# An attention and mixture-of-experts kernel: another order of the work inside a step, and GpSimd held back to the PV products

## The chip, the cores and the metric

The kernel runs on one core of one Trainium2 chip. The metric is device time in microseconds (us), the median of three runs. All data are float32. The core's engines each run their own list of instructions in order, and wait for one another by semaphores (counters): TensorE (PE in the profile, with its weight loads as PEld), VectorE (DVE), ScalarE (ACT), GpSimd (POOL) and SyncE (SP, which only issues DMAs). A "bank" is one of the eight banks of PSUM, into which TensorE writes.

## The reference

Two layers, each a cross-attention and a mixture of experts, on x of 16 batches, 112 rows, 256 columns, with a context of 375 rows per batch:

```
x = x + attention(layernorm(x), ctx, ctx, tau, delta)   # 16 heads of 16
x = x + experts(layernorm(x))

def attention(q, k, v, tau, delta):
    qh, kh, vh = q @ Wq.T + bq, k @ Wk.T + bk, v @ Wv.T + bv     # split into heads
    scores = einsum('blhe,bshe->bhls', qh, kh) * tau + delta
    a = softmax(scores / sqrt(16))
    return einsum('bhls,bshd->blhd', a, vh) @ Wo.T + bo
```

Layer 0 has 64 experts with an inner width of 128, and a shared expert of 256. A sigmoid router picks the 4 best of 8 groups, and then 8 experts per row. Layer 1 has 8 experts with an inner width of 704, of which a softmax router picks 2. Each row's results are added up with the router's weights.

## The kernel before

**Stages.** Attention of layer 0, experts of layer 0, attention of layer 1, experts of layer 1. The change is nearly all in the two attentions. An attention runs in 16 steps, one per batch. A step has four quads (`NQ = 4`), each of four heads.

**A quad.** Its work is a chain over the engines:

1. `score_rows` (L627): TensorE multiplies queries and keys, rows of the output being queries. DVE takes the maximum of each row in two halves (`row_max`, L1047).
2. `max_T` (L635): TensorE transposes the four columns of maxima, ACT copies them out (`max_ev`, L1574), and a DMA by SP puts them beside the queries as one more row of the operand (`max_row`).
3. `scores_T` (L653): the scores again, transposed, with the maximum already subtracted by that extra row. ACT takes the exponential in two halves (L1567), which go to SBUF.
4. `pv` (L668): the exponentials times the values; a column of ones gives the softmax's sum. ACT copies the result out (`out_ev`, L1580).

`score_rows` and `scores_T` use TensorE in row tiles (four heads beside one another in the rows of the array), `pv` in column tiles. All other work uses the whole array.

**Jobs.** Between these, TensorE does jobs of neighbouring steps: `XT`, `Q`, `K0`, `K1` (normalised x transposed, queries, keys) for step n+2, `V01` and `V2` (values) for n+1, `OT`, `O2T`, `OP` (output projection) for n−1, then `XT2` (the second normalised x, transposed) and `LG` (router's logits) for n−1, and `RK` (ranks of the rows within their experts) for n−2. The tables `BETWEEN` and `BEHIND` say which quad they stand in. L556 is all transposes of x and o, L561 all projections, L575 is `OT`, L608 and L609 are `RK`.

**The order on TensorE in quad i** (`body`): score rows of quad i+2, maxima transposed of quad i+1, PV of quad i−1, the jobs "between", transposed scores of quad i, the jobs "behind". In layer 0 two multiplications that nobody reads (`idle`, L675) stand ahead of each step's second `scores_T`.

**GpSimd** (`body0`, `body1`). In each quad it first waits with `after_scores` until `scores_T` of the same quad is done (semaphore `scores_T_mm`). Behind this wait stand, in layer 0, the indirect DMAs (L1898) that write rows of an earlier step to the experts that they chose: one, three, two and two of them in quads 0 to 3. In layer 1 it issues eight indirect DMAs (L1912) that fetch the results of layer 0's experts, and two of L1898. In quad 1, behind its three DMAs, stands the second layer norm of step n−1. In layer 0 GpSimd does all of it (`normalise(1, …)`: L1854, L1856, L1868, giving `xn2`, in the trace `xn`). In layer 1 it does only the deviation (L1854, L1856), and DVE the normalisation (`LN2`, L1067). TensorE's job `XT2`, in quad 2, waits for it.

**DVE** has its order in the tables `WORK` (L1157 on): `MAX` is the second half of a row maximum, `OT`, `OP`, `RK` the reading of those jobs' banks, `MOM2` mean and variance for the second norm, `R0` to `R4` the router, `SLOT` and `W80`, `W81` the rows' places and weights, `C0` to `C3` the adding up of fetched results.

**Loops.** Steps 0, 1 and the last two are written out; between them an engine loops over pairs of steps (`Fori`; on DVE and ACT with more steps written out).

**End.** The experts of layer 1 add their tiles to `acc`, a tensor in the chip's memory, by indirect DMAs (L2064). When all have landed (`s_fin`), SP and ACT copy `acc` to the output (L543, L1830).

Of the kernel before, what the change touches and what calls it, by code (L numbers as in the profile page):

```python
# [61 lines left out]
ZEROS = 32  # L62

# [23 lines left out]
def build(nc, a, out):  # L87
# [12 lines left out]
    with ctx:  # L100
# [131 lines left out]
        acc = nc.dram_tensor("acc", [TB + P, D], F32, kind="Internal").ap()  # L232
# [30 lines left out]
        JOBS = ("OT", "O2T", "OP", "XT", "Q", "XT2", "K0", "LG", "K1", "V01", "V2", "RK")  # L263
# [13 lines left out]
        s_mt, s_mev, s_mx = sem("max_T_mm"), sem("max_T_ev"), [sem(f"max_row_in{u}") for u in range(2)]  # L277
# [11 lines left out]
        s_w8, s_acc, s_add, s_fin = sem("weights_in_rows"), sem("residual_out"), sem("tile_added"), sem("all_added")  # L289
# [17 lines left out]
        s_out = sem("out_done")  # L307
# [5 lines left out]
        def quarters(i):  # L313
# [12 lines left out]
        FIRST_JOBS = ((("K0", 0), ("V2", 0), ("K1", 0), ("XT", 0), ("Q", 0), ("XT", 1), ("V01", 0), ("K0", 1), ("K1", 1), ("ROW0", 0), ("Q", 1), ("BO", 0), ("ROW1", 0), ("MAX", 0), ("FILL", 8)),  # L326
                      (("UP3", 0), ("XT", 0), ("Q", 0), ("DOWN3", 0), ("ROW0", 0), ("XT", 1), ("Q", 1), ("ROW1", 0), ("MAX", 0), ("BO", 0)))
# [3 lines left out]
        OPENING_BETWEEN = (), (), (("XT", 2),), (("V2", 1),)  # L331
        OPENING_BEHIND = (), (("V01", 1),), (("K0", 2), ("Q", 2)), (("K1", 2),)
        ON_SIX = ("Q", "V01", "K0", "K1")

        SCORES_T = (4, 5, 0, 1)
# [6 lines left out]
        FILL_SCORES = (4, 6, 0, 0), (0, 0, 0, 0)  # L342

        IDLE_FOR = {"Q": 0, "K0": 7, "K1": 7}

        def jobs_of(l, b):

            if l and isinstance(b, int) and b == 0:
                return OPENING_BETWEEN, OPENING_BEHIND
            return BETWEEN, BEHIND  # L350

        def next_layer(l, j, b, r):

            return l == 0 and j in ("K0", "K1", "V01", "V2") and not in_layer(b, r)
# [5 lines left out]
        def bodies(eng, L, body, first, last, at_start=2, at_end=2):  # L360

            base = B * L.number
            first()
            for b in range(at_start):
                body(base + b, b, b % 2)
            with eng.Fori(0, (B - at_start - at_end) // 2) as i:
                body(i * 2 + (base + at_start), i * 2 + at_start, 0)
                body(i * 2 + (base + at_start + 1), i * 2 + (at_start + 1), 1)
            for b in range(B - at_end, B):
                body(base + b, b, b % 2)  # L370
            last()
# [10 lines left out]
        added = acc[0:TB, :].rearrange("(p r) d -> p (r d)", p=P)  # L382
        result = out.rearrange("b q d -> (b q) d").rearrange("(p r) d -> p (r d)", p=P)

# [4 lines left out]
        def _(sp):  # L389
# [6 lines left out]
            def key_rows(n, u):  # L396

                sp.wait_ge(ev["K0"], n + 1)
                hold(sp)
                sp.wait_ge(ev["K1"], n + 1)  # L400
                for j in range(QUAD):
                    sp.dma_start(kT4[ROW * j:ROW * j + DH, u], kf[j % 2 * 64:j % 2 * 64 + 64, j // 2, :]).then_inc(s_kin, 16)
# [6 lines left out]
            def max_row(n, u, i):  # L409

                sp.wait_ge(s_mev, n * NQ + (i + 1))
                sp.dma_start(qT4[MAXIMUM:P:ROW, u, i, :], mT[:, i % 2, :]).then_inc(s_mx[i % 2], 16)
# [16 lines left out]
            def stream(L):  # L429
# [3 lines left out]
                def body(n, b, u):  # L433
                    for i in range(NQ):
                        if i < NQ - 1:
                            max_row(n, u, i + 1)
# [1712 lines left out]
```

## Time and profile before

| what | value |
|---|---|
| median of 3 runs | 1313.51 us (1310.02 to 1314.06) |
| span of the profiled execution | 1311.0 us |
| TensorE busy | 1221.2 us, 93% |
| DVE busy | 829.9 us, 63% |
| GpSimd busy | 539.5 us, 41% |
| ACT busy | 495.5 us, 38% |
| clock granted to TensorE | 9 tenths in nearly all 40 slices, 7 in four, 6 in one |

The profile gives one execution. Its span lies 2.5 us under the median of the runs, inside their spread. TensorE's clock has two levels, 2.4 GHz (shown as 1.00) and 1.2 GHz (0.50). The busy times are modelled for TensorE, whose instructions overlap. So the time of a piece of its work is best read from start to start.

### The profile page before, as it was taken

The page shows a single profiled execution, that of the slowest core. Times are in us where ns is not written, and L with a number is a line of the kernel's source. Part 1 is how long each engine was busy: PE and PEld are TensorE (multiplying, and loading weights), DVE is VectorE, ACT ScalarE, POOL GpSimd, SP SyncE. Part 2 cuts the span into 40 slices and gives each one's busy share as a digit, 9 for nine tenths or more (in the row PEclk, how much of TensorE's full clock was granted, in tenths as well). Part 3 has the DMA queues.
Part 4 walks back from the last instruction along what each step waited for, and adds up shares of the span by engine and source line. Part 5 has one row for each costly group of instructions (what it writes and reads, how often), then busy time and mean ns, then how long its engine had stood idle before and what let it go on. Part 6 is the DMA issues. An engine that isn't in the chain of part 4 may idle for free. (4 is left out here: it accounts for less than half of the span.)

```text
span 1311.0 us, 40484 instructions
## 1 busy us (share of the span) xinstructions
PE 1221.2 (93%) x12894; PEld 949.1 (72%) x12895; DVE 829.9 (63%) x2657; ACT 495.5 (38%) x1255; POOL 539.5 (41%) x691
## 2 busy tenths in 40 slices
PE   5999999999977999999879999999999889999995
PEld 3666666666645988888556666666666889999995
DVE  3468777787767666666475777787865444444442
ACT  2454545454421434344224545554543121222121
POOL 1135656656473001100476676766522213333331
PEclk9999999999979999999979999999996999999998
DMA  4334444446545678865333333333324113354322
GB/s 113 104 118 145 133 148 137 144 134 203 152 136 184 200 203 235 262 187 160 105 87 91 99 104 101 93 101 97 87 56 181 54 38 101 100 161 115 101 35 81
DMA packets 115803, 166.65 MB, mean 127 GB/s; under 512 B 26480, under 2 KB 96768, under 8 KB 114672
## 3 DMA queue, kind: packets, MB, share of 16 engines
q0 software_dynamic: 22672, 58.41, 16.6%
q1 hardware_dynamic: 46496, 54.35, 14.3%
q10 hardware_dynamic: 46560, 52.98, 12.5%
q8 instruction: 36, 0.59, 0.2%
q14 instruction: 39, 0.32, 0.1%
HBM read 87.82 MB, written 63.49 MB: 115 GB/s over the span
## 5 line engine op out<-in xcount | busy, mean ns | idle before, releaser
L1047 DVE TENSOR_REDUCE mx<-banks 112x2 f32<-112x750 f32 x256 | 235.9, 936 | 93.1 <-PE banks L627 79.6
L1898 POOL DMA_INDIRECT xs_d<-xns,idx x160 | 155.6, 973 | 159.9 <-PE banks L653 113.9
L1567 ACT ACTIVATE shared_buf<-banks 125x672 f32<-125x672 f32 x256 | 173.1, 728 | 99.3 <-PE banks L653 98.2
L1912 POOL DMA_INDIRECT kept<-y_d,yidx x128 | 125.5, 980 | 115.4 <-issue 86.7
L919 PEld LDWEIGHTS banks<-xT,attn_buf 128*128 128x128 f32 x1364 | 158.7, 194 | 5.1 <-DVE xT L1433 3.6
L919 PE MATMUL banks<-xT,attn_buf 128*128 128x128 f32 x1364 | 159.0, 277 | 3.4 <-DVE xT L1433 3.4
L864 PE MATMUL banks<-xT,staged 128*128 128x128 f32 x1064 | 142.6, 277 | 7.1 <-DVE staged L1444 6.8
L864 PEld LDWEIGHTS banks<-xT,staged 128*128 128x128 f32 x1064 | 129.2, 192 | 11.9 <-DVE xT L1433 8.2
L653 PE MATMUL banks<-attn_buf 18*125 18x112 f32 x3072 | 121.5, 288 | 11.1 <-DVE mx L1047 6.4
L2064 POOL DMA_INDIRECT acc<-shared_buf,ids x31 | 57.9, 1866 | 166.9 <-ACT shared_buf L1798 127.4
L653 PEld LDWEIGHTS banks<-attn_buf 18*125 18x125 f32 x3072 | 98.7, 188 | 36.4 <-issue 18.0
L627 PE MATMUL banks<-attn_buf 17*112 17x375 f32 x1024 | 116.9, 526 | 3.1 <-ACT shared_buf L1567 2.4
L668 PE MATMUL banks<-shared_buf,vv 125*17 125x112 f32 x3072 | 115.6, 264 | 0.4 <-issue 0.4
L561 PE MATMUL banks<-attn_buf,wk 128*128 128x375 f32 x256 | 99.5, 511 | 12.7 <-DMA wv<-in_wv 10.3
L1574 ACT ACTIVATE mT<-banks 4x112 f32<-4x112 f32 x128 | 32.3, 253 | 204.2 <-PE banks L668 197.0
L561 PE MATMUL banks<-wv,attn_buf 128*125 128x256 f32 x384 | 102.6, 404 | 0.7 <-ACT qT L1603 0.7
L668 PEld LDWEIGHTS banks<-shared_buf,vv 125*17 125x17 f32 x3072 | 82.7, 97 | 5.4 <-issue 2.8
L927 PE MATMUL banks<-ringbuf,shared_buf 128*128 x372 | 85.4, 379 | 0.0
L561 PEld LDWEIGHTS banks<-wv,attn_buf 128*125 128x125 f32 x384 | 68.7, 192 | 18.6 <-issue 6.6
L1518 DVE TENSOR_TENSOR shared_buf<-sgate,banks 128x512 f32<-128x512 f32 x32 | 22.0, 687 | 94.4 <-ACT sgate L1789 94.4
L1754 ACT ACTIVATE sgate<-banks 128x128 f32<-128x128 f32 x133 | 36.9, 277 | 117.3 <-PE banks L864 117.3
L872 PE MATMUL banks<-ringbuf,shared_buf 128*128 x264 | 78.8, 380 | 0.0
(214 smaller groups left out, 1959.7 us busy)
## 6 DMA issues: line engine op xcount, KB each, us to landing
shared_buf<-xs_d SPq DMA_DIRECT2D x136, 128.0 KB, 2.4
y_d<-shared_buf ACTq DMA_DIRECT2D x132, 128.0 KB, 2.5
ringbuf<-in_we SPq DMA_DIRECT2D x6, 2176.0 KB, 8.2
ringbuf<-in_we POOLq DMA_DIRECT2D x32, 384.0 KB, 4.6
attn_buf<-attn_buf SPq DMA_DIRECT2D x128, 93.8 KB
attn_buf<-in_ctxT ACTq DMA_DIRECT2D x29, 375.0 KB
xs_d<-zrow ACTq DMA_DIRECT2D x16, 512.0 KB
y_d<-zrow ACTq DMA_DIRECT2D x16, 512.0 KB
```

The lines of the kernel that those rows point to most:

```text
L561: last = pe.matmul(dst, lhs(k), rhs(k), start=(k == 0), stop=(k == KD - 1))
L627: last = pe.matmul(bank[j][0:Q, 0:S], qT4[rows, u, i, :], kT4[rows, u, i, :], start=True, stop=True, tile_position=(ROW * j, 0))
L653: last = pe.matmul(bank[SCORES_T[j]][0:KT, t * Q:(t + 1) * Q], kT4[rows, u, i, t * KT:(t + 1) * KT], qT4[rows, u, i, :], start=True, stop= ...
L668: last = pe.matmul(M0[ROW * j:ROW * j + DV, 0:Q], vv[:, u, t, h * DV:(h + 1) * DV], pT[:, i % 2 * QUAD + j, t * Q:(t + 1) * Q], start=(t = ...
L864: last = pe.matmul(bank[u % 2][:, j * P:(j + 1) * P], staged0[:, u % 2, (k * 2 + j) * P:(k * 2 + j + 1) * P], xT[:, u % 2, k, :], start=(k ...
L872: pe.matmul(bank[6 + u % 2][:, 0:D], hT[:, u % 2, 0:P], ringbuf[:, bass.ds(col + 2 * L.up, D)], start=True, stop=True).then_inc(s_dn[0], 1)
L919: last = pe.matmul(dst, weights[:, k * 2 * L.I + c * P:k * 2 * L.I + (c + 1) * P], xT[:, u % 2, k, :], start=(k == 0), stop=(k == KD - 1))
L927: last = pe.matmul(bank[7][:, 0:D], hT[:, u % 2, c * P:(c + 1) * P], ringbuf[:, bass.ds(col + 2 * L.up + c * D, D)], start=(c == 0), stop= ...
L1047: dve.tensor_reduce(mx[:, i % 2, 2 * p:2 * p + 2], banks[0:Q, 2 * p:2 * p + 2, 0:S], AX.X, ALU.max).then_inc(s_max, 1)
L1567: act.activation(pT[:, slot:slot + 2, :], banks[0:KT, first_bank:first_bank + 2, 0:ST * Q], ACT.Exp, scale=0.25).then_inc(s_exp, 1)
L1898: pool.indirect_dma_start(xs_d[L.number], bass.IndirectOffsetOnAxis(ap=idx[:, b % 2, k:k + 1], axis=0), rows, None).then_inc(s_scat[b % 2] ...
L1912: pool.indirect_dma_start(yg[:, u, k, :], None, y_d, bass.IndirectOffsetOnAxis(ap=yidx[:, u, k:k + 1], axis=0)).then_inc(s_gat[u][k * 4 // ...
```

## The change

- **Order on TensorE.** In quad i: transposed scores of quad i, and directly behind them the score rows of quad i+3 (`AHEAD = 3`); then all of the quad's jobs in one block; then PV of quad i itself, and the maxima of quad i+3. The tables `FULL` (with opening and closing forms) replace `BETWEEN` and `BEHIND` and give each job a bank. `V01` becomes `V0` and `V1`.
- **Banks.** Score rows in banks 0 to 3, transposed scores in 4 to 7, PV in bank 0, maxima in bank 1. The jobs use banks 4 to 7, so each waits for the half of the exponentials that reads its bank.
- **`idle`** goes from the steps and from the opening of layer 0.
- **Loops** of the attentions: all 16 steps are written out on TensorE, DVE, ACT and SP.
- **DVE, ACT, SP.** `WORK` is dealt anew. In layer 1 `LN2` moves from quad 2 to the end of quad 1, and `MAX` moves ahead of `RK`, `R1`, `SLOT`. ACT does a quad's exponentials first and then copies. SP's `body` issues the DMAs in another order, keys in two halves.
- **GpSimd** waits for the PV products of the quad (`after_outputs`, `pv_mm`) where it waited for the transposed scores. In layer 1 `apply(0)` moves ahead of the last two fetches.
- **End.** `acc` is the output tensor itself, with 128 more rows that the host cuts off. The copy at the end goes.
- SP and DVE mask the counts that they take from the tables with 1023 before they wait on them.

```diff
-        BETWEEN = (("XT", 2),), (("O2T", -1),), (("RK", -2),), (("V2", 1),)
-        BEHIND = ((("Q", 2), ("OT", -1)), (("V01", 1), ("OP", -1)), (("K0", 2), ("XT2", -1)), (("K1", 2), ("LG", -1)))
+        FULL = ((("OT", -1, 4), ("V2", 1, 5), ("XT", 2, 6), ("V0", 1, 7)),
+                (("O2T", -1, 4), ("Q", 2, 5), ("OP", -1, 6), ("V1", 1, 7)),
+                (("K0", 2, 5), ("RK", -2, 4), ("XT2", -1, 6)),
+                (("K1", 2, 4), ("LG", -1, 5)))
...
                     for i in range(NQ):
-                        if i < 2:
-                            score_rows(n, u, i + 2)
-                        elif in_layer(b, 1):
-                            score_rows(n + 1, 1 - u, i - 2)
...
+                        ahead = quad_ahead(n, b, u, i)
+                        scores_T(n, u, i, b, taken)
+                        if ahead:
+                            score_rows(*ahead, (s_mev, n * NQ + (i + AHEAD)))
+                        taken = []
+                        for j, r, k in jobs_of(l, b)[i]:
+                            prev = closing.get(k, (s_max, n * (2 * NQ) + 2 * NQ)) if k < 4 else (s_exp, n * (2 * NQ) + (2 * i + (1 if k < 6 else 2)))
...
+                        pv(n, u, i, ahead)
+                        if ahead:
+                            max_T(ahead[0], ahead[2], MAX_BANK)
...
-                def scores_T(n, u, i, b):
...
-                    if isinstance(b, int) and b == 0:
-                        idle(FILL_SCORES[l][i], bank[SCORES_T[0]])
-                    elif l == 0 and i == 1:
-                        idle(2, bank[SCORES_T[0]])
...
                 else:
-                            (("R1", -2), ("R2", -2), ("MAX", 0), ("C2", 3), ("OP", -1)),
-                            (("MOM2", -1), ("RK", -2), ("MAX", 0), ("LN2", -1), ("C3", 3), ("MOM", 3)),
+                            (("MAX", 0), ("OP", -1), ("MOM2", -1), ("R1", -2), ("R2", -2), ("LN2", -1)),
+                            (("MAX", 0), ("RK", -2), ("C2", 3), ("C3", 3), ("MOM", 3)),
...
-                def after_scores(n, i):
-                    pool.wait_ge(s_st, n * NQ + (i + 1))
+                def after_outputs(n, i):
+                    pool.wait_ge(s_pv, n * NQ + (i + 1))
...
                 def body0(n, b):
...
-                    after_scores(n, 1)
+                    after_outputs(n, 1)
                     if in_layer(b, -3):
                         scatter(L, n - 3, b - 3, 3, 3)
                     if in_layer(b, -1):
                         normalise(1, n - 1, b - 1)
...
-            sp.wait_ge(s_fin, 1)
-            sp.dma_start(result[0:P // 2], added[0:P // 2]).then_inc(s_out, 16)
-            sp.wait_ge(s_out, 32)
```

The order on TensorE, steady steps of layer 0. First the kernel before, from the queries' projection of quad 0 to the score rows in quad 2 (L627 score rows, L635 maxima, L668 PV, L653 transposed scores, L561 with `wv` values):

```order
L561 MATMUL banks<-xnT,wq 128x112 x4
L575 MATMUL banks<-con,oT 112x128 x4
L627 MATMUL banks<-attn_buf 112x375 x4
L635 MATMUL banks<-con,mx 4x112
L668 MATMUL banks<-shared_buf,vv 17x112 x12
L556 MATMUL banks<-con,o 128x112 x2
L675 MATMUL banks<-con 128x128 x2
L653 MATMUL banks<-attn_buf 125x112 x12
L561 MATMUL banks<-wv,attn_buf 125x256 x4
L561 MATMUL banks<-wo,o2T 112x256 x2
L627 MATMUL banks<-attn_buf 112x375 x4
```

Then the changed kernel, from the transposed scores of quad 1 to `XT2` in quad 2 (L651 transposed scores, L633 score rows, L669 PV, L641 maxima, the last row is `XT2`):

```order
L651 MATMUL banks<-attn_buf 125x112 x12
L633 MATMUL banks<-attn_buf 112x375 x4
L565 MATMUL banks<-con,o 128x112 x2
L570 MATMUL banks<-xnT,wq 128x112 x4
L570 MATMUL banks<-wo,o2T 112x256 x2
L570 MATMUL banks<-wv,attn_buf 125x256 x2
L669 MATMUL banks<-shared_buf,vv 17x112 x12
L641 MATMUL banks<-con,mx 4x112
L651 MATMUL banks<-attn_buf 125x112 x12
L633 MATMUL banks<-attn_buf 112x375 x4
L570 MATMUL banks<-attn_buf,wk 128x375 x2
L616 MATMUL banks<-sel,con 112x64
L617 MATMUL banks<-sel,ones 128x64
L565 MATMUL banks<-con,xn 128x112 x2
```

In the first piece the array goes from row tiles (L627) to column tiles (L635, L668), to the whole array (L556), to row tiles (L653) and to the whole array again, between two groups of score rows. In the second the two row-tiled groups stand together, all jobs behind them, and PV behind the jobs.

GpSimd in quad 1 of a steady step of layer 0, before (L1898 the writes to the experts, L1854, L1856 and L1868 the second norm):

```order
L1898 DMA xs_d<-xns,idx 123008x256 [waits xn2_copied,scores_T_mm,slots_done] x2
L1898 DMA xs_d<-xns,idx 123008x256 x2
L1854 TENSOR_SCALAR veps<-mv 112x1 [waits var_x]
L1856 TENSOR_TENSOR rstd<-veps,con 112x1 [waits veps_x]
L1868 TENSOR_SCALAR xn<-resid,mv,rstd 112x256 [waits XT2_mm,xn2_copied,rstd_x]
```

And in the changed kernel, at the same place:

```order
L1860 DMA xs_d<-xns,idx 123008x256 [waits xn2_copied,pv_mm,slots_done] x2
L1860 DMA xs_d<-xns,idx 123008x256 x2
L1816 TENSOR_SCALAR veps<-mv 112x1 [waits var_x]
L1818 TENSOR_TENSOR rstd<-veps,con 112x1 [waits veps_x]
L1830 TENSOR_SCALAR xn<-resid,mv,rstd 112x256 [waits XT2_mm,xn2_copied,rstd_x]
```

The instructions are the same and in the same order. Only the semaphore at their head is another one. (Rows of one kind are counted together here: the first of the four is the one of quad 0, the other three are quad 1's.)

## Rows read from the trace of the kernel before

**Rows 1.** Windows of the two attentions: us, busy (x) by engine, PEclk, DMA share, GB/s.
```profile
38.80:371.00 332.20, 324.01 (x4454) 223.81 (x4456) 241.30 (x923) 165.50 (x399) 179.93 (x233) 1.00 0.47 145
679.00:1020.00 341.00, 326.87 (x4388) 222.39 (x4384) 246.11 (x682) 165.45 (x409) 194.02 (x272) 0.96 0.35 101
```

**Rows 2.** Waits of PE, 60 to 320 us: waited for: total, times, longest us.
```profile
PE banks L653 <- DVE mx L1047: 3.4, 9, 0.7
```

**Rows 3.** Waits of PE, 700 to 980 us (layer 1).
```profile
PE banks L556 <- POOL xn L1868: 7.6, 12, 1.5
```

**Rows 4.** Timeline of PE, one step of layer 0: start, length, what [idle before].
```profile
153.92 0.90 PE L627 MATMUL banks<-attn_buf 17*112 17x375 f32 x8
...
155.62 1.13 PE L561 MATMUL banks<-wv,attn_buf 128*125 128x256 f32 x4
156.68 0.92 PE L653 MATMUL banks<-attn_buf 18*125 18x112 f32 x24
157.53 1.53 PE L561 MATMUL banks<-attn_buf,wk 128*128 128x375 f32 x4
158.90 0.51 PE L561 MATMUL banks<-rw,xn2T 128*112 128x64 f32 x4
...
166.44 0.92 PE L653 MATMUL banks<-attn_buf 18*125 18x112 f32 x24
167.29 1.99 PE L561 MATMUL banks<-wv,attn_buf 128*125 128x256 f32 x8
169.12 1.03 PE L561 MATMUL banks<-wo,o2T 128*112 128x256 f32 x4
170.08 0.90 PE L627 MATMUL banks<-attn_buf 17*112 17x375 f32 x8
170.91 0.26 PE L635 MATMUL banks<-con,mx 112*4 112x112 f32 x1
...
175.22 0.90 PE L627 MATMUL banks<-attn_buf 17*112 17x375 f32 x8
```

**Rows 5.** Groups of PE's instructions by line, 100 to 300 us: the idle multiplications.
```profile
L675 PE MATMUL banks<-con 128*128 128x128 f32 x40 | 6.2, 278 | 0.0
```

**Rows 6.** Page, costliest groups: ACT's exponentials, mean ns of one half.
```profile
L1567 ACT ACTIVATE shared_buf<-banks 125x672 f32<-125x672 f32 x256 | 173.1, 728 | 99.3 <-PE banks L653 98.2
```

**Rows 7.** Timeline of GpSimd, quad 1 of the same step of layer 0.
```profile
168.26 0.94 POOL L1898 DMA_INDIRECT xs_d<-xns,idx  x1 [4.08 <-PE banks L653]
...
170.74 0.94 POOL L1898 DMA_INDIRECT xs_d<-xns,idx  x1 [0.30 <-issue]
171.86 0.23 POOL L1854 TENSOR_SCALAR veps<-mv 112x1 f32<-112x1 f32 x1 [0.18 <-DVE mv L1026]
...
172.86 1.31 POOL L1868 TENSOR_SCALAR xn<-resid,mv,rstd 112x256 f32<-112x256 f32 x1
```

**Rows 8.** Timeline of all engines, layer 1: second norm, then a quad's first fetch.
```profile
840.84 0.24 POOL L1854 TENSOR_SCALAR veps<-mv 112x1 f32<-112x1 f32 x1 [1.03 <-DVE mv L1026]
...
841.11 0.93 DVE L1047 TENSOR_REDUCE mx<-banks 112x2 f32<-112x750 f32 x1
...
841.99 0.41 DVE L1067 TENSOR_SCALAR xn<-resid,mv,rstd 112x256 f32 x1
...
845.70 0.92 PE L653 MATMUL banks<-attn_buf 18*125 18x112 f32 x24
...
846.94 1.06 POOL L1912 DMA_INDIRECT kept<-y_d,yidx  x1 [0.93 <-PE banks L653]
...
848.31 0.95 POOL L1912 DMA_INDIRECT kept<-y_d,yidx  x1 [0.30 <-issue]
```

**Rows 9.** Timeline of PE, layer 1: the two longest waits.
```profile
700.39 0.39 PE L556 MATMUL banks<-con,xn 112*128 112x112 f32 x2 [1.55 <-POOL xn L1868]
...
990.69 0.38 PE L556 MATMUL banks<-con,xn 112*128 112x112 f32 x2 [1.45 <-DVE xn L1067]
```

**Rows 10.** Windows just behind these waits; PEclk is third from the end.
```profile
701.80:705.00 3.20, 3.20 (x16) 2.58 (x19) 0.86 (x3) 2.02 (x4) 1.32 (x2) 0.50 0.46 120
991.90:995.00 3.10, 3.10 (x30) 2.20 (x30) 2.75 (x10) 0.40 (x2) 0.00 (x0) 0.50 0.03 5
999.00:1015.00 16.00, 15.59 (x154) 11.30 (x154) 8.47 (x32) 5.70 (x14) 3.75 (x7) 0.50 0.80 316
```

**Rows 11.** Timeline of all engines, the end.
```profile
1302.34 0.61 SPq L543 DMA_DIRECT2D out<-acc  x1
```

More of the change, by code:

```diff
@@ L260, in table_values, with counts @@
                 skip_runtime_bounds_check_because="the table holds rows and columns in range for any routing")[1]
-        JOBS = ("OT", "O2T", "OP", "XT", "Q", "XT2", "K0", "LG", "K1", "V01", "V2", "RK")
+        def counts(eng, row, first, count, top):
+            handle = {SP: nc.sync, DVE: nc.vector}[eng]
+            held = []
+            for k, v in enumerate(table_values(eng, row, first, count, top)):
+                register = count_registers[eng][k]
+                handle.reg_alu(register, v, COUNT_MASK, ALU.bitwise_and)
+                held.append(register)
+            return held
+        count_registers = {SP: [nc.sync.alloc_register(f"count{k}") for k in range(4)], DVE: [nc.vector.alloc_register(f"count{k}") for k in range(4)]}
+        JOBS = ("OT", "O2T", "OP", "XT", "Q", "XT2", "K0", "LG", "K1", "V0", "V1", "V2", "RK")
         mm = {j: sem(j + "_mm") for j in JOBS}
@@ L1184, in extra @@
                     else:
-                        job(j, n, b, u)
+                        job(j, n, b, u, bank[k] if k else None)
                 def bias():
@@ L1310, in weights_of_last @@
                     extra(("R4", "W80", "W81")[k], B - 1, B - 1, 1)
-                bodies(dve, L, body, first1 if l else first, last, 4, 4)
+                (first1 if l else first)()
+                bodies(dve, L, body, last)
                 return weights_of_last
@@ L1530, in columns @@
                     cols = table_values(DVE, 1, first, count, (L.ring - 1) * L.cols)
-                    return list(zip(cols, table_values(DVE, 2, first, count, L.E)))
+                    return list(zip(cols, counts(DVE, 2, first, count, L.E)))
                 dve.wait_ge(s_tabi, 2)
@@ L1689, in body @@
-                        between, behind = jobs_of(l, b)
-                        for j, r in between[i]:
+                        exp(n, i, 0)
+                        exp(n, i, 1)
+                        if i == 0 and l == 0:
+                            zero_outputs(b)
+                        elif i == 2:
+                            if in_layer(b, 3) or l == 0:
+                                load_ctx((b + 3) % B, 1 - u)
+                            if l == 0 and in_layer(b, 4):
+                                x_row(b, u)
+                        elif i == 3:
+                            zero_rows(b, u)
+                            if l == 0 and 1 <= b <= 9:
+                                layer1_in(b)
```

528 lines of the change are left out of this document (228 added, 300 removed), and 8 rows, old and new, of tables (FIRST_JOBS, WORK).

## Prediction

> **What bounds the kernel now.** I read the windows of the two attentions first. TensorE is busy for 324 of 332 us and for 327 of 341 us, all other engines for at most three quarters of it [rows 1]. So TensorE's own list is the time of a step, and I look for what lengthens or shortens that list. The waits say how little else there is: in layer 0 TensorE waited 3.4 us for row maxima in some 12 steps [rows 2], in layer 1 7.6 us for GpSimd's `xn` in 13 steps [rows 3]. The timeline gives the step: from the score rows at 153.92 to the same ones at 175.22 are 21.3 us [rows 4]. The window of layer 1 gives the same, 341/16 = 21.3. GpSimd is no bound by its busy time (180 to 194 us). But it is a link: TensorE's job `XT2` waits for the second norm, and that stands on GpSimd behind three DMAs.
>
> **The tiling switches.** TensorE is in row tiles for scores, in column tiles for PV (I count the small maxima with it, since they stand beside PV in both kernels) and whole for jobs. What does a switch cost? The eight instructions of two value projections take 167.29 to 169.12 = 1.83 us with a switch ahead and none behind. Four with a switch at both ends take 155.62 to 156.68 = 1.06 us. Four of the same size (`wo`) with a switch behind alone take 169.12 to 170.08 = 0.96 us [rows 4]. So the front end of a switch costs 1.06 − 0.96 = 0.10, an instruction (1.83 − 0.10)/8 = 0.216, the rear end 0.96 − 4 × 0.216 = 0.10: a switch is 0.2 us. There were five per quad; there will be three. 8 fewer per step give −1.5 us (between −1.0 and −2.0).
>
> **The idle multiplications** took 6.2 us in ten steps [rows 5], less where they overlap: −0.55 us per step of layer 0. **Waits for maxima:** with rows three quads ahead they go, −0.3 us per step in layer 0 (3.4/12). In layer 1 the waits for `xn` in `XT` go, −0.6 (7.6/13).
>
> **The jobs wait for exponentials.** They now stand behind transposed scores and score rows only, and use the banks that the exponentials read. Half of the exponentials takes 0.73 us [rows 6]. With a hand-over at either side of it, the score rows (170.08 to 170.91 = 0.83 us [rows 4]) cover most of it. A hand-over is between 0 and the 0.32 us at which GpSimd starts behind a score (845.70 + 0.92 to 846.94 [rows 8]). I take 0.19 each, the middle: 0.73 + 0.38 − 0.83 = 0.28 per quad, +1.1 per step (0 to 2.2).
>
> Without GpSimd's part a step would take 21.3 − 1.5 − 0.55 − 0.3 + 1.1 = 20.05 us in layer 0, and 21.3 − 1.5 − 0.6 + 1.1 = 20.3 in layer 1.
>
> **GpSimd's wait, layer 0.** The new wait is at the same index, but PV of quad 1 now stands at the end of the quad, behind its jobs. Behind the wait are three DMAs, then the norm, and for the norm waits `XT2`, the third job of quad 2. From the end of the products:
>
> - the first DMA started 168.26 − (166.44 + 0.92) = 0.90 us behind the product it waited for; from it to the end of `xn` were 172.86 + 1.31 − 168.26 = 5.9 us [rows 4, 7]. With 0.1 to hand over: 6.9 us.
> - TensorE needs, from PV's end to `XT2`: maxima 0.1, transposed scores 0.85, score rows 0.83, the wait of 0.28, `K0` 1.37 (157.53 to 158.90), `RK` some 0.45 as the logits beside it: 3.9 us [rows 4].
>
> So TensorE stands 3.0 us in each step that has this norm and three DMAs (b ≥ 3, 13 steps). Nothing hides it: behind `XT2` stand PV and all later scores on TensorE's own list. The steps become 23.05 us: 13 × (+1.75) + 3 × (−1.25) = **+19 us**. In the kernel before the same chain began at the quad's transposed scores, ahead of its jobs. `xn` was ready at 172.86 + 1.31 = 174.17 [rows 7], and `XT2` stands right ahead of the score rows of 175.22 [rows 4]: it was in time.
>
> **Layer 1.** Behind the wait stand three fetches at 1.3 us each (846.94 to 848.31), then the deviation, and 1.15 us from its start `LN2` on DVE with 0.41 us [rows 8]: 0.32 + 3.6 + 1.15 + 0.41 = 5.5 us. `XT2` would wait 1.7. But `LN2` now stands on DVE ahead of both halves of the next row maximum, 0.93 us each [rows 8]. So the second half ends at 7.4 and its maxima are due on TensorE at some 4.8 (3.9, `XT2` and PV): a wait of 2.7 in all. The step is 23.0 us: 12 × (+1.7) + 4 × (−1.0) = **+16 us**.
>
> **The end.** The copy is issued at 1302.34 and the span ends at 1311.0 [rows 11]: **−8.6 us**, since the adds into the tensor had to land before, too.
>
> **What I take at nothing.** The unrolled loops (no wait at a loop's turn is among TensorE's waits), the masks on SP and DVE, which wait anyway there, SP's new order (keys must only be there two quads on), the openings (idle work goes, more jobs come): −3 to +3 us together.
>
> Sum without the clock: 1311.0 + 19 + 16 − 8.6 = 1337.4 us.
>
> **The clock.** Behind waits of 1.55 and 1.45 us TensorE's granted clock stood at 0.50 (1.2 GHz) for 3.2 and 3.1 us [rows 9, 10]. That costs half of such a stretch, 1.6 us. A third one, near the end of layer 1, lasted 16 us. Waits of 0.3 to 0.7 us, as those of layer 0 [rows 2], left it at 1.00 over the whole window [rows 1]. The new waits are 2.7 and 3.0 us, twice what was enough before, and there is one in each step. I take 1.8 us for each of 25: **+45 us**. Bounds are 0, if it holds, and 3.2 us each (+80), if it stays low for two such stretches.
>
> The Trainium skill, "TensorE: Matmul & The Clock Gate", section "HAM oscillation — how this bites in real kernels", tells of a kernel that waited for a DMA at each tile and had a throttled stretch behind each wait, which cost half its length. That agrees with the half in rows 10. But its example's waits are 3 to 5 us, and mine lie at or below the lower end. By the example alone the clock would hold here, and the sum would be the 1337.4 us above. The two rows at 1.5 us speak against it, and I follow them; that it holds is the first rival.
>
> Forecast: 1337.4 + 45 = 1382 for the profiled execution. The median lies 2.5 us above it in the kernel before: **1385 us**, own range 1355 to 1420.
>
> **Rivals.**
>
> - *The clock holds.* The stalls come, but TensorE's clock falls at few of them: 1337 + 2.5 = 1340 us (1325 to 1355). For it: fourteen other steps of layer 1, some with waits of 0.6 us and more for `xn`, ran at full clock (0.96 over the window, rows 1). Against: the two long waits.
> - *The clock stays low.* A stretch at half speed makes the rest of the step late, and the next wait comes before it recovers: 25 × 3.2 = 80, 1420 us (up to 1500). For it: the stretch of 16 us. Against: the two others ended by themselves.
> - *GpSimd is in time, and the kernel is faster.* If the second norm came by the time that TensorE wants `XT2`, only the gains are left: 16 × (−1.25) + 16 × (−1.0) − 8.6 = −45, 1268 us; with a wait of half a microsecond in some steps 1278. It decides at a stall of 1.4 us per step (45/32), where kernel and change are even; below it the change wins. That needs GpSimd's chain at 5.3 us instead of 6.9, or TensorE's way to `XT2` longer by 1.6 us, as by a dear wait for exponentials, which would itself eat the gain. For it: the queue's 0.30 us between DMAs might shrink; against: the chain's pieces are all in one row each and are equal in each step.
> - *The wait changes nothing since its DMAs are late anyway.* Then GpSimd would be idle rarely. But it waited 4.08 us for exactly this product [rows 7], so the wait does set its start.
>
> **Chances.** Forecast (clock falls at most stalls) 0.55; clock holds 0.20; clock stays low 0.08; faster 0.11; something between, stalls half hidden, 1295 to 1325 us, 0.06, of it 0.03 within 0.3%. 0.3% (4 us) is about what a measurement of this kernel tells from no change. So faster 0.12, same 0.03, slower 0.85. The range 1328 to 1425 leaves out the faster side and the upper tail.
>
> **What the profile after would show.** Windows of the attentions: steps of some 25 us (23.05 and the clock) where they were 21.3, PE's granted clock below 1.00, near 0.9 in both. Waits of PE: a row "L565 <- POOL xn" with about 13 times 3 us in layer 0; in layer 1 about 1.7 us for DVE's `xn` and another for `mx`. GpSimd's first DMA of quad 1 released by PE's PV line. Right as to switches: the block without a stall (quads 3, 0 and 1 of a step) is shorter than before; the first three steps of layer 0 last about 20 us. The span ends within 3 us of the last add's landing, with no copy. Wrong would be: no wait of TensorE above 1 us in steady steps (then the third rival), or waits of 3 us with the clock at 1.00 (then the first), or steps without a norm that are not shorter than 21.3 us (then the switches are not the gain that I read).

## The result: 1453.6 us, slower by 10.7%

The changed kernel takes 1453.6 us (median of 4 runs, 1446.19 to 1464.69). The kernel before takes 1313.78 us. The ratio is 1.107, with a 95% interval of 1.103 to 1.111. (Runs more than 1.5% above the fastest of their kernel are left out of every comparison here; only two of e4's four are.) Slower was forecast, by 71 us; it became 140 us, and the time lies outside the range (1328 to 1425).

The windows of the changed kernel's trace. The first two are the steps of layer 0 without and with the second norm behind three DMAs, the third is the same kind of step in layer 1; the last four are short stretches behind waits, the last of them in layer 1 (columns as in [rows 1], the granted clock is third from the end):

```profile
33.80:92.80 59.00, 55.25 (x810) 36.91 (x810) 31.64 (x74) 31.05 (x73) 13.01 (x21) 0.94 0.38 107
92.80:395.90 303.10, 254.79 (x3103) 174.00 (x3102) 185.79 (x730) 124.92 (x298) 144.86 (x184) 0.85 0.43 122
780.60:1088.50 307.90, 276.41 (x3102) 189.04 (x3101) 186.78 (x506) 125.74 (x308) 159.62 (x221) 0.77 0.30 78
165.60:167.20 1.60, 1.60 (x54) 1.40 (x53) 0.00 (x0) 0.75 (x3) 0.04 (x1) 1.00 0.04 10
167.30:170.70 3.40, 3.40 (x12) 1.48 (x5) 1.97 (x4) 1.35 (x2) 3.01 (x5) 0.50 0.69 167
191.10:201.20 10.10, 8.84 (x80) 5.67 (x84) 4.05 (x19) 3.02 (x7) 5.84 (x8) 0.50 0.35 105
827.00:843.00 16.00, 16.00 (x132) 10.82 (x122) 10.56 (x33) 5.21 (x12) 7.84 (x11) 0.50 0.32 71
```

The first three steps last 19.7 us (59.0/3). The first three of the kernel before, which also lack some jobs, last 20.7 (from the queries' projection at 36.38 to the one at 98.47 us). The next eleven last 27.6 us each (303.1/11), those of layer 1 28.0 (307.9/11). In [rows 1] TensorE's clock was 1.00 and 0.96; now it is 0.85 and 0.77. The rows below show both halves of the loss: the wait, and what the clock does behind it. First TensorE's timeline in one step of layer 0 (start, length, what, [idle before]):

```profile
157.57 0.77 PE L669 MATMUL banks<-shared_buf,vv 125*17 125x112 f32 x24
158.16 0.36 PE L641 MATMUL banks<-con,mx 112*4 112x112 f32 x2
158.44 0.92 PE L651 MATMUL banks<-attn_buf 18*125 18x112 f32 x24
159.19 0.81 PE L633 MATMUL banks<-attn_buf 17*112 17x375 f32 x8
160.21 1.53 PE L570 MATMUL banks<-attn_buf,wk 128*128 128x375 f32 x4 [0.22 <-ACT shared_buf L1550]
...
165.17 0.38 PE L565 MATMUL banks<-con,xn 112*128 112x112 f32 x2 [3.05 <-POOL xn L1830]
165.49 0.77 PE L669 MATMUL banks<-shared_buf,vv 125*17 125x112 f32 x24
...
168.35 2.67 PE L570 MATMUL banks<-attn_buf,wk 128*128 128x375 f32 x4
```

And GpSimd in the same quad:

```profile
159.23 0.94 POOL L1860 DMA_INDIRECT xs_d<-xns,idx  x1 [5.47 <-PE banks L669]
160.47 0.94 POOL L1860 DMA_INDIRECT xs_d<-xns,idx  x1 [0.30 <-issue]
161.72 0.94 POOL L1860 DMA_INDIRECT xs_d<-xns,idx  x1 [0.30 <-issue]
162.69 0.26 POOL L1816 TENSOR_SCALAR veps<-mv 112x1 f32<-112x1 f32 x1
...
163.71 1.32 POOL L1830 TENSOR_SCALAR xn<-resid,mv,rstd 112x256 f32<-112x256 f32 x1
```

This is the chain of the prediction, piece by piece. PV ends at 158.34, the first of the three DMAs starts 0.89 us later, `xn` is done at 165.03, and `XT2` starts at 165.17. TensorE had been ready at 162.1 and stood for 3.05 us (forecast: 3.0). Behind it `K1` takes 2.67 us where `K0` took 1.53: the clock has halved. The same chain in [rows 7] began 0.90 us behind the *transposed scores*, and TensorE did not wait.

The waits of TensorE, from 92.8 to 395.9 us and then from 780.6 to 1088.5 us (total, times, longest). They answer to [rows 2] and [rows 3]. L633 with `attn_buf<-in_delta` is score rows that wait for the delta row, an operand that SP loads for each step:

```profile
PE banks L565 <- POOL xn L1830: 33.2, 11, 3.0
PE banks L633 <- DMA attn_buf<-in_delta: 7.1, 10, 1.3
...
PE banks L570 <- ACT shared_buf L1550: 2.4, 11, 0.2
```

```profile
PE banks L565 <- DVE xn L1051: 21.1, 11, 3.4
PE banks L669 <- DVE mx L1031: 4.7, 11, 0.5
```

In layer 1 that is 1.9 us a step for `xn` on average (1.73 to 1.76 in nine of the eleven steps; 1.7 was forecast) and 0.4 for the maxima.

The end answers to [rows 11]. The changed kernel's last add:

```profile
1450.31 1.59 POOL L2027 DMA_INDIRECT out<-shared_buf,ids  x1 [5.54 <-ACT shared_buf L1762]
```

It starts 12.5 us ahead of the span's end (1462.8), with no copy behind it. Such an add lands 3.9 us after its issue (median on the page), so 8.6 us are left behind it, where the prediction had at most 3. In the kernel before, with the copy, it was 12.5 us as well:

```profile
1298.47 1.58 POOL L2064 DMA_INDIRECT acc<-shared_buf,ids  x1 [5.54 <-ACT shared_buf L1798]
```

### The profile page after: what moved, and what is told of

Same layout as the page of the kernel before. It is cut to its first block, busy times and chain, and to the rows that moved or that the text cites. A ratio compares the mean times of both kernels' runs of the same rounds, so it can differ in the third digit from the quotient of the medians.

```text
span 1462.8 us, 38776 instructions
## 1 busy us (share of the span) xinstructions
PE 1290.4 (88%) x12798; PEld 994.3 (68%) x12799; DVE 838.0 (57%) x2657; ACT 514.0 (35%) x1287; POOL 536.4 (37%) x691
## 4 chain that ended last, share of the span: by engine, by line
PE 37%; POOL 5%; issue 5%; DVE 4%; ACT 1%; DMA 0%; DVEq 0%; POOLq 0%; ACTq 0%; SPq 0%
PE banks L903 11%; PE banks L570 7%; PE banks L911 5%; POOL kept L1874 3%; PE banks L651 3%; PE banks L669 3%; PE banks L633 2%; DVE mx L1031 2%; PE banks L848 1%; PE banks L584 1%; PE banks L836 1%; PE banks L641 1%; POOL xs_d L1860 1%; PE banks L856 1%; ACT shared_buf L1550 1%
## 5 line engine op out<-in xcount | busy, mean ns | idle before, releaser
L570 PE MATMUL banks<-attn_buf,wk 128*128 128x375 f32 x256 | 132.2, 652 | 16.7 <-DMA wv<-in_wv 8.8
L651 PE MATMUL banks<-attn_buf 18*125 18x112 f32 x3072 | 139.9, 319 | 1.0 <-issue 1.0
L633 PE MATMUL banks<-attn_buf 17*112 17x375 f32 x1024 | 128.9, 577 | 11.9 <-DMA attn_buf<-in_delta 7.4
L651 PEld LDWEIGHTS banks<-attn_buf 18*125 18x125 f32 x3072 | 114.1, 216 | 32.2 <-issue 31.4
L669 PE MATMUL banks<-shared_buf,vv 125*17 125x112 f32 x3072 | 118.6, 297 | 8.2 <-DVE mx L1031 7.8
L570 PEld LDWEIGHTS banks<-attn_buf,wk 128*128 128x128 f32 x256 | 56.5, 244 | 88.9 <-ACT shared_buf L1550 52.2
L2027 POOL DMA_INDIRECT out<-shared_buf,ids x31 | 53.8, 1737 | 171.0 <-ACT shared_buf L1762 128.1
L570 PE MATMUL banks<-wv,attn_buf 128*125 128x256 f32 x384 | 111.4, 420 | 1.3 <-ACT qT L1586 0.7
L669 PEld LDWEIGHTS banks<-shared_buf,vv 125*17 125x17 f32 x3072 | 79.3, 109 | 42.9 <-issue 35.7
L565 PE MATMUL banks<-con,xn 112*128 112x112 f32 x128 | 27.2, 299 | 70.1 <-POOL xn L1830 42.2
L570 PEld LDWEIGHTS banks<-wv,attn_buf 128*125 128x125 f32 x384 | 76.0, 212 | 14.3 <-issue 1.9
L1416 DVE COPY xT<-banks 128x256 f32<-128x256 f32 x166 | 70.1, 422 | 14.6 <-DVE yidx_all L1390 6.2
```

Of the source, the lines that this page charges most:

```text
L570: last = pe.matmul(dst, lhs(k), rhs(k), start=(k == 0), stop=(k == KD - 1))
L633: last = pe.matmul(bank[j][0:Q, 0:S], qT4[rows, u, i, :], kT4[rows, u, i, :], start=True, stop=True, tile_position=(ROW * j, 0))
L651: last = pe.matmul(bank[ROWS_T + j][0:KT, t * Q:(t + 1) * Q], kT4[rows, u, i, t * KT:(t + 1) * KT], qT4[rows, u, i, :], start=True, stop=T ...
L669: last = pe.matmul(bank[OUT_BANK][ROW * j:ROW * j + DV, 0:Q], vv[:, u, t, h * DV:(h + 1) * DV], pT[:, i % 2 * QUAD + j, t * Q:(t + 1) * Q] ...
```

## The experiments

Each ran in turn with the kernel before on one chip; where two experiments are compared below, they may have run on different chips, on which the kernel before took 1311.5 to 1314.6 us. Medians are given, and ratios to the kernel before with their 95% interval.

| run | us | ratio |
|---|---|---|
| changed kernel | 1453.6 | 1.107 (1.103 to 1.111) |
| e1: GpSimd waits for scores again | 1313.3 | 0.9995 (0.998 to 1.001) |
| e2: norm ahead of the DMAs | 1305.6 | 0.995 (0.992 to 0.998) |
| e3: idle work in the stall | 1390.4 | 1.057 (1.054 to 1.060) |
| e4: delta row first | 1441.9 and 1452.5 | none given |
| e5: before, GpSimd waits for PV | 1559.8 | 1.189 (1.182 to 1.196) |
| e6: before, no copy at the end | 1313.8 | 0.999 (0.996 to 1.002) |
| e7: e2 and e4 | 1316.4 | 1.003 (0.999 to 1.006) |
| e8: before, loops written out | 1308.4 | 0.996 (0.993 to 0.998) |
| e9: two DMAs ahead of the norm | 1380.7 | 1.052 (1.045 to 1.058) |
| e10: one DMA ahead | 1325.7 | 1.011 (1.004 to 1.018) |
| e11: e2, zeros early | 1291.9 | 0.983 (0.977 to 0.990) |
| e12: e11, GpSimd waits for scores | 1285.9 | 0.981 (0.974 to 0.988) |
| e13: changed kernel, zeros early | 1449.4 | 1.105 (1.100 to 1.110) |
| e14: e13, idle work in the stall | 1372.1 | 1.045 (1.041 to 1.049) |

### e1: the wait undone

```diff
                 def after_outputs(n, i):
-                    pool.wait_ge(s_pv, n * NQ + (i + 1))
+                    pool.wait_ge(s_st, n * NQ + (i + 1))
```

> The changed kernel with one part undone: GpSimd waits for the transposed scores of the quad again, not for its PV products. Theory A (GpSimd's late start holds up the second norm, TensorE stands before XT2, and its clock falls behind each wait): the waits of 3 us go, steps of 20 to 20.5 us in both layers, clock near 1.00, 1270 to 1290 us. Rival B (the new order on TensorE itself loses the time, by its waits for exponentials and for the delta row): still over 1380 us, steps over 24 us.

Measured: 1313.3 us. This one line carries the whole loss of 140 us, so rival B is out. But the rest of the change did not bring the 45 us that I had counted either (36 in the steps, 8.6 at the end): it is even, and 23 us above the range. Layer 1's steps are mostly 20.5 to 21.1 us, layer 0's go mostly from 20.8 to 23.3. TensorE waits 15.6 us in ten places for the delta row. So something else is late in layer 0, and it was hidden behind the stalls.

### e2: the norm ahead of the DMAs, the wait for PV kept

```diff
-                    if in_layer(b, -3):
-                        scatter(L, n - 3, b - 3, 3, 3)
                     if in_layer(b, -1):
                         normalise(1, n - 1, b - 1)
+                    if in_layer(b, -3):
+                        scatter(L, n - 3, b - 3, 3, 3)
```

(The same in layer 1 with `gather` and `deviation`.)

> The changed kernel, GpSimd still waiting for the PV products, but in quad 1 the second norm (layer 1: its deviation) ahead of the three indirect DMAs. Theory A says that the three DMAs between the wait and the norm, 3.6 us, make the stall: the norm is ready 0.9 + 2.3 + 0.1 = 3.3 us behind PV, before XT2 is reached at 3.9, so no wait for it in layer 0, and the same in layer 1 (0.32 + 1.15 + 0.4 = 1.9 us); 1270 to 1310 us. Rival C (any wait for PV delays GpSimd's whole list of a step, so that it becomes the bound): GpSimd late elsewhere, over 1380 us.

Measured: 1305.6 us, inside the range. GpSimd still waits for PV, and the 140 us are gone all the same. So the wait is dear only together with the three DMAs between it and the norm: taking away either one (e1, e2) takes the loss away. Rival C is out. Layer 1's steps are mostly 20.1 to 20.2 us, where 20.3 was forecast for a step without GpSimd's part. Here is what was left in layer 0, the waits of TensorE from 90 to 305 us, and then the longest one for keys (`attn_buf<-attn_buf`):

```profile
PE banks L633 <- DMA attn_buf<-in_delta: 7.0, 7, 1.6
```

```profile
317.42 0.98 PE L633 MATMUL banks<-attn_buf 17*112 17x375 f32 x4 [5.98 <-DMA attn_buf<-attn_buf]
```

### e3: work in the stall

```diff
+                                if j == "XT2" and (3 <= b < B - 1 if l == 0 else 1 <= b < B - 4):
+                                    wait(pe, s_exp, n * (2 * NQ) + (2 * i + 2))
+                                    idle(7 if l else 10, bank[7])
```

> The changed kernel with idle multiplications into a free bank just ahead of XT2 in the steps with a stall: 10 in layer 0 (2.75 us), 7 in layer 1 (1.9 us), so that TensorE works while it would wait. GpSimd's chain stays as late as before. Theory A with the clock as the larger term: stalls stay in length (a step 23 us), the clock stays at 1.00 behind them, 1340 to 1375 us. Rival D (the stalls are longer than they look, and the clock costs little): the time stays within 15 us of the changed kernel's 1454 us.

Here `idle(n)` is n multiplications that nobody reads. Measured: 1390.4 us, between the two expectations. They make the kernel 63 us faster, since in the filled steps the clock no longer falls. Layer 1 shows it undisturbed, seven steps of this run at 1.00:

```profile
811.70:974.80 163.10, 149.51 (x2073) 105.38 (x2072) 119.11 (x336) 79.43 (x197) 102.38 (x140) 1.00 0.33 93
```

That is 23.3 us a step (forecast for the stall alone: 23.0). The same seven steps of the changed kernel, with the same stalls and nothing in them, take 27.7 us at 0.77:

```profile
809.50:1003.30 193.80, 174.81 (x1975) 119.66 (x1974) 120.79 (x336) 80.09 (x197) 100.39 (x138) 0.77 0.30 78
```

So the clock costs 4.4 us for each stall in layer 1. In layer 0 the late rows (18 us of waits for the delta row and keys from 120.8 to 379.8 us) covered the effect, which is why e13 and e14 were made.

### e4 and e7: the delta row first

```diff
                         hold(sp)
+                        load_delta((b + 2) % B, u)
                         key_rows(n + 2, u, 0)
...
                         key_rows(n + 2, u, 1)
-                        load_delta((b + 2) % B, u)
```

> The changed kernel with SP's DMA of the delta row issued at once when the slot is free, ahead of the first half of the key rows, where it was behind the second. The waits of TensorE's score rows for it (7.4 us in the changed kernel's trace, up to 1.3 us each) go. If each of them also costs clock, 10 to 30 us less than the changed kernel, 1425 to 1445 us; if they cost only themselves, 5 to 8 us less; if the XT2 stall takes them up (GpSimd's chain sets the step), no change.

> The changed kernel with both: the norm ahead of the three DMAs in quad 1 and the delta row's DMA issued first. The norm alone gave 1306 us, with ten waits for the delta row in layer 0 (8.5 us) and steps of 20.4 to 23.5 us there. If the delta row is what is left of layer 0, the steps become 20.2 as in layer 1: 1285 to 1297 us. If the keys' DMA, issued behind it, takes its place: no change, 1300 to 1310 us.

Measured: 1441.9 and 1452.5 us on the changed kernel, which itself goes from 1446 to 1465, so no gain that two runs could show. On top of e2 it is 1316.4 us, 11 us slower than e2 and above both ranges. In e7 TensorE waits 23.7 us in 19 places ahead of score rows, in layer 1 as well. For what, the trace does not name; that it is the keys, which were moved back, is likely and not shown. A better place among SP's own DMAs is not the remedy. What runs beside them is (e11).

### e5: the wait for PV in the kernel before

```diff
                 def after_scores(n, i):
-                    pool.wait_ge(s_st, n * NQ + (i + 1))
+                    pool.wait_ge(s_pv, n * NQ + (i + 1))
```

> The kernel before with GpSimd's wait alone changed: PV products of the quad instead of its transposed scores (and the masked counts). Its order on TensorE stays, in which PV of quad 1 stands in quad 2. Theory A: the second norm comes 6.9 us behind PV's end, TensorE reaches XT2 some 3.2 us behind it (transposed scores, K0, switches), a wait of 3.7 us in layer 0 and about 3 in layer 1, each with a stretch of low clock: 13 and 12 times (3.3 + 2.7) us, +150, 1440 to 1480 us. Rival B (the wait is dear only together with the new order): under 1380 us.

This run also masks the counts, as the changed kernel does (e6 and e8 too). Measured: 1559.8 us, +245 us and 80 us over the upper end. The wait needs no new order to be dear; in the old order, where PV of a quad stands a quad later, it is dearer still. In layer 0 the stall is 3.4 us (37.1 us in 11 times) and its steps 28 us. In layer 1 steps reach 34 to 39 us at a clock of 0.73: there `XT` waits for GpSimd's `xn` too. I had not counted a second stall.

### e6: no copy at the end

The kernel before with `acc` as the output tensor, without `s_fin` and the two DMAs.

> The kernel before with the sums in the output tensor and no copy at the end. The prediction's term: -8.6 us, 1305 us. Rival, from the trace of the changed kernel (its last add is issued 12.5 us ahead of the end of the span, as in the kernel before, though no copy stands between): 0, within 2 us of the kernel before.

Measured: 1313.8 us, ratio 0.999. The copy, whose later half lands 8.3 us after its issue, costs nothing. Also without it the span ends 12.4 us behind the start of the last add (1301.81 to 1314.2). What fills this time no row shows. It isn't the copy.

### e8: loops written out

The kernel before with all 16 steps of both attentions written out on TensorE, DVE, ACT and SP.

> The kernel before with the attentions' loops written out (and the masked counts), nothing else. The prediction took it at nothing: within 3 us of the kernel before. Rival: the longer program costs (instruction fetch by DMA, queue 8 moved 1.34 MB in the changed kernel and 0.59 before): 5 to 15 us more.

Measured: 1308.4 us, ratio 0.996 (0.993 to 0.998): 6 us faster, where I had taken nothing. Ten steady steps of layer 0, first of the kernel before, then of e8:

```profile
118.60:331.70 213.10, 209.20 (x2859) 144.66 (x2859) 164.53 (x649) 106.58 (x261) 130.76 (x167) 1.00 0.49 150
```

```profile
117.40:329.60 212.20, 208.31 (x2862) 145.69 (x2862) 164.87 (x649) 106.53 (x260) 131.29 (x167) 1.00 0.50 153
```

That is 0.1 us a step, 0.9 us in ten, so these steps explain little of the 6. I can't name the piece. The rival, that the longer program costs 5 to 15 us, is out.

### e9 and e10: shorter stalls

```diff
                     if in_layer(b, -3):
-                        scatter(L, n - 3, b - 3, 3, 3)
+                        scatter(L, n - 3, b - 3, 3, 2)
                     if in_layer(b, -1):
                         normalise(1, n - 1, b - 1)
+                    if in_layer(b, -3):
+                        scatter(L, n - 3, b - 3, 5, 1)
```

(e10: one ahead, two behind. The same in layer 1.)

> The changed kernel, GpSimd waiting for PV, with two of quad 1's three indirect DMAs ahead of the norm and one behind it. By theory A the wait before XT2 becomes 3.0 - 1.25 = 1.8 us in layer 0 and some 1.4 in layer 1. The stalls alone: 25 x 1.25 = 31 us less than the changed kernel's 1454. If the clock falls behind a wait of this length as behind the 3 us ones (as behind the two waits of 1.5 us in the kernel before), its cost stays: 1415 to 1430 us, clock still near 0.89. If it falls in some steps only: 1350 to 1410 us.

> The same with one DMA ahead of the norm and two behind. The wait becomes about 0.5 us in layer 0 and near 0 in layer 1. Waits of this length left the clock alone in layer 0 of the kernel before, so both terms go: 1310 to 1330 us, clock over 0.95. If short waits cost clock too: over 1350 us.

Measured: 1380.7 us and 1325.7 us. Both lie in the range for a clock that falls in some steps only, or in none. With two DMAs ahead, the wait for `xn` is 1.8 us in layer 0, as expected. In layer 1 it is 0.5 us where I had expected 1.4, with two waits of about 0.5 us for maxima behind it. Most steps there are 22.1 us, but some are 24.3: the clock falls behind some of these waits and not behind others that are the same (7 us at 0.50 from 812 to 819 us, none in the next four steps). In layer 0 the steps go from 22.4 to 29.2. With one ahead, the wait is 0.5 us in layer 0 and gone in most steps of layer 1, which are 20.8 to 20.9 us at 1.00. So each DMA in the chain costs first its own 1.25 us, and then the clock. Three DMAs cost 148 us against e2, two 75, one 20: the price grows faster than the wait.

### e11 and e12: the zeros early

ACT fills 512 KB of the experts' input (`xs_d`) with zeros in each step of layer 0, and 1806 KB more in step 12. The kernel before issues these DMAs in quad 1; the change had moved them to quad 3. (A second filling, of `y_d`, stays where it was. The norm is ahead of the DMAs as in e2.)

```diff
                         if i == 0 and l == 0:
                             zero_outputs(b)
+                        elif i == 1:
+                            zero_rows(b, u)
...
                         elif i == 3:
-                            zero_rows(b, u)
```

> The changed kernel with the norm ahead of the DMAs (1306 us) and ACT's filling of 512 KB with zeros issued in quad 1 of a step, as in the kernel before the change, where it was moved to quad 3, in which the keys and the delta row are loaded. If the filling is what makes the delta row and the keys late in layer 0, its ten waits (8.5 us, and 6 us in step 13) go and the steps there become 20.2 us: 1280 to 1295 us. If not: 1300 to 1310 us.

> The same as the run before with GpSimd waiting for the transposed scores. Theory A says that with the norm ahead of the DMAs the wait for PV costs nothing: within 5 us of the run before. If GpSimd's early DMAs disturb DVE or the DMA queues (steps of layer 1 were 20.9 us with the early wait and 20.2 with the norm ahead and the late one), it is 5 to 12 us slower than the run before.

Measured: 1291.9 us and 1285.9 us. The filling was what made delta row and keys late: from 93 to 322 us only 2.7 us of waits for the delta row are left, and the wait of 6 us is gone. That one stood behind the large filling, which e2 issues here:

```profile
302.02 0.54 ACTq L1632 DMA_DIRECT2D xs_d<-zrow  x1
```

What the fillings and SP's small DMAs share, no row shows. The steady steps of e12, with GpSimd waiting for scores, from layer 0 and layer 1:

```profile
112.70:316.00 203.30, 194.00 (x2825) 134.95 (x2823) 173.57 (x648) 112.34 (x271) 134.17 (x170) 1.00 0.56 165
733.20:955.70 222.50, 212.33 (x3106) 147.76 (x3104) 185.42 (x523) 123.28 (x308) 145.86 (x202) 1.00 0.37 98
```

Ten steps in 203.3 us and eleven in 222.5: 20.3 and 20.2 us, where the prediction had 20.05 and 20.3 for a step without GpSimd's part. With the norm first it matters little for which semaphore GpSimd waits; what difference there is favours the scores (1291.9 against 1285.9, each interval over 1% wide, so not settled). The expected loss of 5 to 12 us did not come. e12 is the fastest version, 2% under the kernel before (0.974 to 0.988).

### e13 and e14: the stall, with and without the clock

e13 is the changed kernel with e11's move of the zeros alone, e14 is e13 with e3's idle work.

> The changed kernel with ACT's zero-filling issued in quad 1 of a step and nothing else: the norm stays behind the three DMAs, so the stalls stay. If the late rows add to the stalls and the clock, 10 to 20 us less than the changed kernel, 1434 to 1444 us. If stall and clock take them up (as the delta row's early DMA changed nothing): within 5 us of 1454 us.

> The same with idle multiplications ahead of XT2 in the steps with a stall (10 in layer 0, 7 in layer 1). The stalls alone, on top of the version without them (1286 us): 13 x 3.0 + 11 x 3.0 = 72 us, so 1358 us, with steps of 23.2 us in both layers and the clock at 1.00 in steady steps. What the run before has over this one is the clock's cost: by the prediction 45 us, by layer 1's steps of 27.7 against 23.3 us some 4 us for each of 24 stalls, 95 us.

Measured: 1449.4 us and 1372.1 us (1358 was expected for e14). The late rows cost the changed kernel 4 us, which is less than the spread of its runs; the stalls cover most of them. What lies between these two runs is the clock: 77 us. It is rather more, since e14 has stretches at 0.50 where nothing is filled in (one from 964 to 972 us). Nine steps of layer 0 and seven of layer 1 in e14, whose TensorE works while it would wait:

```profile
141.70:352.90 211.20, 195.62 (x2723) 142.28 (x2722) 150.96 (x586) 100.33 (x244) 120.58 (x152) 1.00 0.49 144
782.80:945.80 163.00, 149.41 (x2073) 105.37 (x2072) 119.10 (x337) 79.24 (x197) 102.38 (x140) 1.00 0.34 93
```

(It still waits 0.7 us for `xn` in layer 0 and twice 0.5 us for maxima in layer 1.) And nine and six in e13, whose TensorE stands:

```profile
148.30:390.60 242.30, 205.76 (x2539) 140.12 (x2538) 152.10 (x600) 102.25 (x244) 119.73 (x152) 0.86 0.44 125
829.00:998.90 169.90, 153.87 (x1693) 105.26 (x1692) 102.98 (x288) 68.65 (x169) 87.53 (x120) 0.75 0.29 77
```

Steps of 23.5 and 23.3 us against 26.9 and 28.3: the clock costs 3.4 us per stall in these steps of layer 0 and 5.0 in these of layer 1. Over all eleven steps of layer 1 that have the stall it is 4.4 (307.9 us in e13, 259.1 in e14).

## Why the prediction was wrong, point by point

- **The step that failed is the clock's term.** I took 1.8 us for each of 25 stalls, 45 us, from two stretches of 3.2 and 3.1 us in [rows 10]. It is 77 us (e13 less e14), 3.1 us for each, close to the 3.2 that I had named as the outer bound. What I had wrong is how long the clock stays low. In the changed kernel a stretch of 3.4 us behind the stall at 165.17 costs 1.7 us, as assumed. But it is an exception. Another of layer 0 lasts 10 us (191.1 to 201.2), and in layer 1 they last 6 to 17 us. Six of the eleven are 13 us or longer (one covers 827 to 843 and a little on either side); the steps there are 25.4 us or 27.5 to 29.6. The stretch of 16 us in [rows 10] was in front of me, and I left it to a rival with a chance of 0.08. Nor is the stretch of 3.1 us behind the wait of 1.45 us in [rows 9] a rule. In e8 and e6, which do the same work at this place, the same wait is 1.46 us and is followed by these stretches, first e8, then e6:

```profile
988.00:1007.00 19.00, 18.61 (x184) 12.34 (x184) 8.98 (x31) 6.16 (x16) 3.23 (x4) 0.50 0.65 249
995.00:1017.00 22.00, 21.64 (x217) 13.91 (x218) 9.91 (x31) 6.49 (x17) 3.51 (x6) 0.50 0.54 215
```

- **The rival "the clock holds" is refuted,** and with it the reading of the Trainium skill's example ("TensorE: Matmul & The Clock Gate", section "HAM oscillation — how this bites in real kernels") by which only waits of 3 to 5 us matter. Waits of 1.9 us for `xn` and 0.4 for `mx` per step of layer 1 brought the clock to 0.77. (The waits of layer 0, 3.05 us, do lie in the example's range.) "Stays low" was the nearer case, though its 1420 us was short as well.
- **The stall, its place and its cause held.** 3.05 us against 3.0 in layer 0; e2 shows that the DMAs between the wait and the norm make it. In layer 1 TensorE waits 2.35 us a step, partly at the lower clock; at full clock a step with the stall is 3.1 us longer (23.3 in e14, 20.2 in e12), against 2.7. Their sum is 80 us (e14 less e11), against some 71 (13 × 3.0 + 12 × 2.7). The 12 was miscounted: GpSimd has both the three fetches and the deviation in eleven steps, and the trace has eleven waits.
- **The gains of the new order held.** Switches, idle work and maxima less the wait for exponentials: 20.3 and 20.2 us (e12) against 20.05 and 20.3. Only this sum was measured, not its parts. The wait for exponentials is 0.22 us a quad, forecast 0.28; the middle of 0 and 0.32 is 0.16 and not the 0.19 that I took, and with it the forecast would have been 0.22.
- **The end: −8.6 us forecast, 0 found** (e6). That the copy ends with the span does not show that the span waits for the copy.
- **The loops: nothing forecast, −6 us found** (e8).
- **The late rows were missed.** I judged SP's new order by the place of its own DMAs, and did not follow ACT's fillings from quad 1 to quad 3, beside them. In the changed kernel that costs some 4 us; without the stall it costs 14 (e2 less e11).
- **The rival "GpSimd is in time" had a wrong sum.** The gain of 45 us was divided by all 32 steps, but the stall stands in 25 of them by my own count: kernel and change would be even at a stall of 1.8 us, not 1.4.

The differences, from e11 on, which has all of the change but the stall and the late rows: 1291.9 + 80 (stall) + 77 (clock) + 4 (late rows) = 1453 us. They add up because each is the difference of two neighbouring runs; this is a division of the loss and no test of it. The first number is below the kernel before by 21 us, the gain of the new order and the loops.

The forecast was 69 us short. Of these, 32 are the clock's term (77 for 45) and 4 the late rows. The other 32 are in the sum without the clock: 1340 us on the median's scale, where the run that shows it, e14, has 1372. I had put the openings of the layers and the stage between them at nothing. In the traces of the kernel before and of e14, between the first and the last PV product of a layer, layer 0 is 33 us longer (19 forecast) and layer 1 19 us (16 forecast). The stage between them is 7 us longer, where nothing was forecast (in e12, without the stalls, 7 us too). What follows the last product is 1 us longer (−8.6 forecast), and what comes ahead of the first 2 us shorter. What in the stage between is slower, I did not find out.

**What stays open:** how long the clock stays low behind a given wait, and why equal waits differ; what fills the 12.5 us behind the last add; by what the fillings delay SP's DMAs; where exactly the written-out loops gain; and whether e12's early wait is really better than e11's.

## What to carry to other kernels

- When a wait is put ahead of a list, look for what stands last on the list, not first. Here three DMAs that nobody was in a hurry for stood ahead of a norm that TensorE needed; exchanging them gave back 148 us and left GpSimd's wait as it was.
- A stall of TensorE of two to three microseconds that returned in every step cost itself (80 us) and once more as much in clock (77 us). A stretch at the lower clock that was read once is no measure of the next one: look for the longest, too. Or put work into the stall that keeps the engine busy.
- Count a gain for a DMA at the end of a kernel only when a run without it shows that the span gets shorter.

## What the runs showed of the hardware

- Work without use, 10 or 7 multiplications of 128 × 128 ahead of a wait (2.45 and 1.81 us in the trace of e14), made the kernel 77 us faster (e14 against e13), with the granted clock at 1.00 where it had been 0.86 and 0.75.
- No single length of wait decides in these runs whether the clock falls: with two DMAs ahead (e9) steps of 22.1 and 24.3 us, with the same waits of 0.5 us each, stand beside one another in layer 1. Waits of 0.5 us for `xn` in layer 0 of e10 left it at 1.00; one of 0.87 us in layer 1 (at 917 us) was followed by 7 us at 0.50.
- Behind a wait of 1.45 or 1.46 us at the same place of the program, the granted clock was 0.50 for 3 us, then again for 17 us after 3 us at 1.00, in one execution (the kernel before), and for 20 and 23 us without a break in two others (e8, e6).
- Fillings issued by ACT beside SP's small DMAs made TensorE wait up to 1.6 us for the delta row behind 512 KB, and 6 us for keys behind 1806 KB more (e2). Issued in quad 1 (e11) they left no wait for the delta row over 1.2.
- From the start of the last indirect add to the end of the span it is 12.3 to 12.5 us in all sixteen kernels here, with and without a copy of 1.8 MB behind it.
